# Local attention: a loop of three rounds written out as twelve turns with constant indices

### Which function is being tuned?

```python
def _layer(x, wqkv, qs, ksc, wo, lg, lb, w1, b1, w2, b2):
    b, n, _ = x.shape
    h = shift_token(x)
    qkv = h @ wqkv
    q, k, v = jnp.split(qkv, 3, axis=-1)
    ...
    q = l2norm(q) * qs
    k = l2norm(k) * ksc
    q, k = rotary_xpos(q, k)
    o = local_attention(q, k, v)      # windows of 64, each with the one before it
    o = o.transpose(0, 2, 1, 3).reshape(b, n, INNER)
    x = x + o @ wo
    h = shift_token(x)
    ...                               # layer norm over the features, lg and lb
    h = h @ w1 + b1
    a, g = jnp.split(h, 2, axis=-1)
    h = a * jax.nn.gelu(g, approximate=False)
    x = x + h @ w2 + b2
    return x
for l in range(DEPTH):                # 2 layers
    x = _layer(x, wqkv[l], q_scale[l], k_scale[l], wo[l], ln_g[l], ln_b[l], w1[l], b1[l], w2[l], b2[l])
...
x = x + jnp.tanh(g_ffn[0]) * _L0_ffn_ref(_layernorm(x, axis=-1), ...)
```

### Which lines change?

The loop is gone: all 20 turns are written out with Python integers as indices, so that each engine's program holds twelve turns of instructions in place of four for this part. Tile addresses and wait counts in turns 4 to 15 are constants.

```diff
@@ -868,16 +868,8 @@
         def turns(eng, turn):
 
 
-            def at(i):
+            for i in range(N + LAG):
                 turn(i % VRING, *[i - s if 0 <= i - s < N else None for s in range(LAG + 1)])
-            for i in range(VRING):
-                at(i)
-            with eng.Fori(1, N // VRING) as k:
-                for c in range(VRING):
-                    i = k * VRING + c
-                    turn(c, i, i - 1, i - 2, i - 3, i - 4)
-            for i in range(N, N + LAG):
-                at(i)
```

### What does the profiler show before the change?

One profiled execution on the slowest core, in us unless ns is written; L12 is line 12 of the kernel. 1 busy time (PEld: TensorE's weight loads), 2 busy tenths in 40 slices (PEclk: granted clock), 3 DMA queues, 4 the chain that ended last, 5 costly groups with the idle time before them and its releaser, 6 DMA issues. The chain is left out here.

```text
span 1991.1 us, 34953 instructions
## 1 busy us (share of the span) xinstructions
PE 1617.9 (81%) x10205; PEld 612.8 (31%) x10205; DVE 837.2 (42%) x1065; ACT 1243.2 (62%) x1505; POOL 566.3 (28%) x1141
## 2 busy tenths in 40 slices
PE   6899999999999999725666666379999999996193
PEld 3311111111111111113444444233333333334193
DVE  5304810101010010176767677437766766774322
ACT  4799999999999999615555455234444444441021
POOL 2333333333333333201111111033323434430334
PEclk9999999999999999957778787679999999998597
DMA  5653154000000000040000000350000000000511
GB/s 167 119 83 110 19 64 54 0 0 0 0 0 0 0 0 0 0 123 16 12 12 11 11 16 6 85 154 0 0 0 0 0 0 0 0 0 4 177 51 43
DMA packets 55032, 66.54 MB, mean 33 GB/s; under 512 B 11784, under 2 KB 45042, under 8 KB 53922
## 3 DMA queue, kind: packets, MB, share of 16 engines
q1 hardware_dynamic: 53954, 63.81, 14.0%
q0 software_dynamic: 1024, 2.10, 0.4%
HBM read 49.43 MB, written 10.70 MB: 30 GB/s over the span
## 5 line engine op out<-in xcount | busy, mean ns | idle before, releaser
L400 ACT ACTIVATE a_probs<-a_psS 128x1536 f32<-128x1536 f32 x544 | 735.3, 1459 | 20.0 <-PE a_psS L639 18.7
L647 PE MATMUL a_acc<-a_probs,a_VS 128*32 128x512 f32 x3264 | 435.5, 606 | 0.0
L639 PE MATMUL a_psS<-a_QT,a_KT 64*128 64x512 bf16 x1638 | 327.3, 385 | 30.7 <-ACT a_probs L400 27.4
L1903 DVE TENSOR_TENSOR c_ring<-c_ring 128x1024 f32<-128x1024 f32 x160 | 235.4, 1502 | 114.1 <-ACT c_ring L1790 114.1
L516 DVE COPY a_accS<-a_acc 128x512 f32<-128x512 f32 x8 | 5.5, 692 | 641.4 <-PE a_acc L647 641.4
L1790 ACT ACTIVATE c_ring<-c_psS 128x1024 f32<-128x1024 f32 x176 | 179.7, 1021 | 91.6 <-PE c_psS L2008 54.1
L326 POOL COPY a_VS<-a_V 128x36 f32 x408 | 88.7, 218 | 437.9 <-PE a_acc L647 437.9
L639 PEld LDWEIGHTS a_psS<-a_QT,a_KT 64*128 64x128 bf16 x1638 | 60.5, 94 | 435.6 <-ACT a_probs L400 190.7
L2002 PE MATMUL c_psS<-c_QP,c_KT 64*128 64x512 f32 x712 | 189.9, 633 | 0.4 <-issue 0.4
L2047 PE MATMUL c_acc<-c_ring,c_VS 128*64 128x512 f32 x704 | 172.2, 606 | 2.2 <-ACT c_ring L1790 2.2
L322 POOL COPY a_KT<-a_K 128x256 bf16 x408 | 152.9, 400 | 61.1 <-PE a_psS L639 57.8
(11 more groups left out here) (370 smaller groups left out, 2095.8 us busy)
## 6 DMA issues: line engine op xcount, KB each, us to landing
a_K<-a_k_parts SPq DMA_DIRECT2D x36, 208.0 KB
a_K<-in_full_mask SPq DMA_DIRECT2D x4, 1664.0 KB, 13.7
c_mask<-in_full_mask SPq DMA_DIRECT2D x1, 6656.0 KB, 29.3
a_k_parts<-a_K SPq DMA_DIRECT2D x11, 384.0 KB, 2.5
b_vs<-b_v SPq DMA_DIRECT2D x32, 128.0 KB, 2.3
d_w<-in_d_w SPq DMA_DIRECT2D x2, 2048.0 KB, 14.8
a_K<-a_tail SPq DMA_DIRECT2D x6, 416.0 KB
c_ctxT<-in_ctxT SPq DMA_DIRECT2D x1, 2496.0 KB, 14.2
```

Of the source, the lines that this page charges most:

```text
L400: act.activation(probs[:, k, :], psS[k % 2][:, :], ACT.Exp).then_inc(exps, 1)
L639: last = pe.matmul(psS[k % 2][:, r * HALF:(r + 1) * HALF], KT[rows, c, j // 2, :], QT[rows, half, j // 2, :], start=True, stop=True)
L647: last = pe.matmul(acc[SLOT * j:SLOT * (j + 1), half, :], VS[:, c, SLOT * j:SLOT * (j + 1)], probs[:, b // 3, b % 3 * HALF:(b % 3 + 1) * H ...
L1903: dve.tensor_tensor(dsum[:, :, cols], dsum[:, :, cols], probs[:, s, :, cols], ALU.add).then_inc(summed, 1)
```

### How long did it take before?

| what | value |
|---|---|
| time, median of 3 runs | 1993.9 us (1993.06 to 1996.55) |
| the profiled execution: its own time, its span | 1993.31 us, 1991.1 us |
| granted TensorE clock, mean of the span | 0.905 |
| busy over the span | TensorE 81%, ScalarE 62%, VectorE 42%, GpSimd 28% |
| stretch 956 to 1024 us (inside the loop): busy | TensorE 44.19, VectorE 50.36, ScalarE 37.11, GpSimd 8.26 of 68 us |

### What did the forecast say?

The prediction took VectorE to bound the kernel where the change acts; 10.3 us for two jumps and 14 us for register work gave 24 us, so 1993.9 - 24 = 1970 us, 8 in 10 between 1961 and 1981 us.

### Faster or slower?

Run time went down by 1.5%.

The changed kernel takes 1963.4 us, the kernel before 1993.9 us: ratio 0.985, with a 95% interval of 0.983 to 0.986, or 30 us less. The profiled execution after took 1963.37 us, with a span of 1961.6 us and a granted clock of 0.908.

The account below looks back on a forecast made before the run.

Parts of the forecast that it names:

- VectorE is the bound there: In the loop's 12 turns VectorE bounds the kernel; TensorE, ScalarE and GpSimd wait for microseconds in each turn.
- Nearly without pause: In the loop's 12 turns VectorE works nearly without pause; its waits for TensorE are short hand-backs.
- A jump back costs 5 us, and two go away: Second and third rounds: about 5 us more each, 2.8 us VectorE idle, the rest TensorE's late restart; 10.3 us saved.
- Register work costs VectorE 1.4 us a turn, of which 1.2 will come: VectorE's pauses ahead of indexed addresses or computed waits in the loop: 12 x 1.2 = 14 us saved.
- The reservation for later hand-backs from TensorE: In each loop turn some TensorE hand-backs come later in return, so 1.2 us is gained of about 1.4 us.
- The sum, 24 us, 1970 us: Whole kernel: 10.3 us for jumps plus 14 us for register work; 1993.9 - 24 = 1970 us.
- The way to the other side: Written-out code stalls on fetch in each of 12 turns, 34 us against 24, about 2004 us; slower given 0.04.

Follow-up runs that it names:

- a second build of the changed kernel: Against the kernel before, turns 4 to 15 written out in a loop that runs once, on every engine; 1961.9 us, ratio 0.985.

### Why was the prediction right, and where it missed?

The main cause: VectorE sets the pace of the local attention, and the change takes idle time out of VectorE's own program. With VectorE alone written out the kernel took 1969.0 us, with the four other engines written out and VectorE left in its loop 1991.3 us, against 1991.9 us for the kernel before, timed beside these two. The change itself, all five written out, took 1963.4 us against 1993.9. In the twelve turns of the loop, 278.5 us before and 249.3 after in one profiled execution each, the 29.2 us are made up so:

- 10.4 us: two jumps back that stalled on code. With nothing edited but the place of VectorE's loop body in its program, which now began on a block boundary, the stretch fell from 278.5 to 268.1 us. About half of it is VectorE's two pauses (2.87 and 2.72 us), the rest is longer waits behind them, for TensorE at its lower clock.
- 15.6 us: register work on VectorE. With VectorE written out the stretch fell on to 252.5 us, 1.3 us less for each turn. Most of it is tile addresses: with these alone made constant, and the wait counts still from registers, the first four turns took 84.7 us in place of 89.4, 1.2 us a turn. (That kernel works on the first round's tiles in every round, so it serves as a measurement only.)
- 3.0 us: register work on GpSimd, 252.5 to 249.4 us when GpSimd was written out as well.
- TensorE, ScalarE and SyncE: 0.1 us, 249.4 to 249.3 us, which is nothing: a second build of the changed kernel gave 249.0.

Step by step:

1. *VectorE is the bound there.* Right: written out alone VectorE brought most of the gain, and the four others without it next to none. "Nearly without pause" was too strong: in the first round VectorE was busy for 66.4 of 89.4 us. Its two waits of 0.8 us a turn for TensorE stayed as they were.
2. *A jump back costs 5 us, and two go away.* The size was right (10.3 forecast, 10.4 measured), the reason only in part. The forecast gave 2.8 us of each jump to VectorE's pause and the rest to TensorE, which was to restart late.

   TensorE's own jump has no part in that: with the four other engines written out and VectorE in the loop, the second round still took 5.4 us more than the first (88.5 and 93.9 us), and with only VectorE's loop body moved and TensorE still jumping, the rounds were equal (89.7 and 89.2 us). TensorE stood still for 3.04 us because VectorE did, and then worked at a granted clock of 0.50, its lower level (1.2 GHz): 32 matmuls took 1.99 us, and 1.10 us at 1.00 once the body was moved. VectorE's next three waits grew by 1.9 us with it. That the standstill brought the clock down is not shown by a run of its own; with the four others written out the clock was 0.50 behind the pause as well (1040 to 1044 us).

   Nor is the jump by itself the price of VectorE's pause: with VectorE's body 55 instructions shorter the loop jumped without a pause, and so, but for 0.08 us, it did with the full body of 378 on a boundary. By these runs the pause is a fetch of code: the trace has one instruction transfer inside each pause, and 5 transfers on its queue in the loop once the body was placed, where there were 15, with none near the jumps. The transfer itself fills only a tenth of the pause (0.3 us); what the rest is spent on, no run shows.

   The Trainium skill, "Runtime: NRT & Kernel Launch", section "Instruction fetch mechanics", says that a taken branch to code outside the two blocks an engine holds has to wait for a fetch; the trace agrees that a fetch decides, with 2.87 and 0.08 us of idle time at the same jump. The page gives blocks of 16 KiB, or 256 instructions; the packets on the queue in question are about 8 KB (0.25 MB in 30 packets, on the page of the kernel before), and with VectorE alone written out, transfers at 1039.1, 1090.6, 1141.8 and 1192.4 us have 125 to 129 of its instructions between one and the next. So the transfers here are half the page's block.
3. *Register work costs VectorE 1.4 us a turn, of which 1.2 will come.* Nearly right for VectorE: 1.3 us came, 15.6 us in all for the forecast 14. The reservation for later hand-backs from TensorE was a little too large.
4. *The sum, 24 us, 1970 us.* This is the step that missed by size: 29.2 us came in the stretch. The larger part of the gap is a term that was not in the sum, GpSimd's 3.0 us. The forecast put nothing down for GpSimd, because it waits for microseconds in each turn, and so it does (11 of 89 us busy in four turns). But it runs beside VectorE's rotation and slows it, and in the loop it started 0.36 us later, deeper in that rotation (0.49 us behind its release in place of 0.13). VectorE's instructions beside it took 3.01 us, and 2.75 us with GpSimd written out.
5. *The way to the other side: the new code stalls in each of the twelve turns, 2.8 us each, and the kernel gets slower.* It did not happen. Written out, ten of the twelve turns last 20.7 us, and the whole excess over that is 249.3 - 12 x 20.68 = 1.1 us, with one pause of 0.5 us on VectorE.

What stays open: outside the twelve turns the span moves by up to 4 us between kernels (1710.6 to 1714.3 us), in both directions. The granted clock moves with it in two stretches: in 890 to 898 us it was 0.50 before and 0.90 after, and in turns 16 to 19 0.77 before and 0.66 after, where the same 207 matmuls were busy for 28.1 and 31.3 us. The two nearly cancel here (2.9 us won, 3.9 lost), and no run was made to find what shifts them.

### What carries over to other kernels?

Read a loop round by round on the engine that bounds it: an idle time that stands only ahead of the body's first instruction, from the second round on, may be code being fetched, and an instruction transfer inside it says so. Here, putting the body's head on a block boundary removed it, and so did a shorter body, without writing the loop out. Register addresses cost where their engine is the bound, here 1.2 us in a turn of 22 us, mostly through tile indices and less through wait counts; look also at a mostly idle engine whose work falls beside that of the one that bounds. A loop of one round does not keep its registers: here 806 instructions were gone, as many but 15 as without the loop, so the instruction count has to be read before such a run is taken for one with registers.

### What did the runs show of the hardware that was not expected?

- A jump back by itself was free on VectorE (0.08 us of idle time, or none); the same jump with 378 instructions placed otherwise stood still for 2.87 and 2.72 us, and the round came out 5 us longer.
- Behind that standstill TensorE worked at a granted clock of 0.50, and the same 32 matmuls took 1.99 us in place of 1.10 us at 1.00.
- VectorE's scaling of 128 elements took 0.35 us when GpSimd's multiplication started after it and 1.14 us when it started before, while the two rotations behind it then took 1.61 us in place of 2.66. The Trainium skill, "SBUF — State Buffer", section "Terms", says that VectorE and GpSimd share a pair of ports that one of them holds for a whole instruction while the other stands still. The trace agrees in so far as an instruction of 0.35 us took 0.8 us more beside GpSimd's of 1.25 us; which ports it waited for, no run here shows.
